# Per-engine step orders for eight transformer turns, with ln and exp of a batch as separate steps

## What was changed

The loops are gone: all eight turns are written out for every engine, semaphore targets become constants, and the three parameter tiles with their copies are gone (activations read the table of parameters of all turns). Each engine gets its own list. A prime means again that the step is done one pass later, so now the steps from D to G run in the pass of the next turn on TensorE, and ScalarE switches between the two passes at another place than TensorE. Ln and exp of a batch become the steps S and s, which can stand apart. E waits for the second-to-last W of its own list, and the loads of weights wait for the last step of the kind. The batches are taken in another order, and the steps M0 and M1 stand between the last A and the first B.

```diff
-        ORDER = """Te F3' A0 A1 f3' A2 G3' S0 Pa A3 S1 V0 S2 V1 X0 S3 V2 V3 Tg Pf B0 M0 B1 C0 Pq M1
-            c0 C1 B2 D0 E0 c1 D1 C2 W0 E1 c2 B3 F0 D2 M2 W1 C3 E2 f0 G0 W2 c3 D3 F1 f1 E3 F2
-            W3 G1 f2 M3 G2""".split()
+        PE_ORDER = """D0' X0 C1' C2' E0' D1' W0' E1' F0' D2' W1' C3' G0' E2' F1' D3' W2' E3' F2' W3' G1' A0 F3' G2' A2 G3'
+            A1 A3 M0 M1 B0 B3 C0 B1 M3 B2 M2""".split()
+        ACT_ORDER = """D2' X0 W1' G0' E2' D3' W2' E3' W3' Te G1' A0 G2' A2 A1 G3' S0 S2 A3 S1 s1 s2 s0 S3 s3 Tg B0 B3 B1 B2
+            D0 E0 D1 W0 E1""".split()
+        DVE_ORDER = """F3' A0 f3' A2 S0 S2 A1 S1 A3 S3 V0 V3 M0 V2 V1 M1 C0 c0 C1 c1 M3 C2 c2 F0 M2 f0 C3 c3 F1 f1 F2 f2""".split()
+        POOL_ORDER = """F3' B0 B3 C0 B1 B2 C1 C2 W0 F0 W1 C3 F1 W2 F2 W3""".split()
+
+        def walk(order):
+            marked = [(o.rstrip("'"), o.count("'")) for o in order]
+            turns = NL + max(late for _, late in marked)
+            return [(t - late, o) for t in range(turns) for o, late in marked if 0 <= t - late < NL]
...
-        def turns(eng, walk):
-            walk(0)
-            with eng.Fori(1, NL) as t:
-                walk(t)
-            walk(NL)
...
                 def S_(t, o, b):
                     n = count(t, o)
                     act.wait_ge(s_chain, 4 * n - 2)
                     nc.scalar.activation(qv[:, b, :], qv[:, b, :], ACT.Ln, bias=ones_col[:, :],
-                                         scale=ks_eps[:, b:b + 1]).then_inc(r_up, 1)
-                    act.wait_ge(r_up, 2 * n - 1)
+                                         scale=ks_eps[:, b:b + 1]).then_inc(ln_up, 1)
+
+                def inverse(t, o, b):
+                    act.wait_ge(ln_up, count(t, f"S{b}"))
                     nc.scalar.activation(qv[:, b, :], qv[:, b, :], ACT.Exp, scale=-1.0).then_inc(r_up, 1)
...
-                    nc.scalar.activation(g[:, odd(o, t), :], pG, ACT.Gelu_apprx_tanh, bias=pcol(name)).then_inc(g_up, 1)
+                    nc.scalar.activation(g[:, odd(o, t), :], pG, ACT.Gelu_apprx_tanh, bias=pcol(name, t)).then_inc(g_up, 1)
...
-                    first = [e for e in ORDER if e[0] == "E"]
-                    j = first.index(o) - 2
-                    wait(act, g_mm, count(t + j // B, "W" + first[j][1:]))
+                    if n > 2:
+                        t2, e2 = [x for x in PE_STEPS if x[1][0] == "E"][n - 3]
+                        act.wait_ge(g_mm, count(t2, "W" + e2[1]))
...
-                def P_(t, o):
...
-                turns(dve, walk)
+                dve.wait_ge(misc_up, 1)
+                for t, o in DVE_STEPS:
```

More of the change, by code:

```diff
@@ L115, in layer0 @@
         par_rows = sb("par_rows", [NL * NPAR, D])
[L116 to L119, removed]
+        par = sb("par", [P, NL, NPAR])
         ksum = sb("ksum", [P, B])
@@ L147, in layer0 @@
             eq_up ek_up r_up g_up h_up x_up
-            em_up a_up kk_up kv_up s_chain v_up stat_up veps_up pq_up pa_up pf_up z_up moe_up y_up rstd_up
+            em_up a_up kk_up kv_up s_chain v_up stat_up veps_up ln_up z_up moe_up y_up rstd_up
             fin_T fin_up""".split()
@@ L154, in layer0 @@
          eq_up, ek_up, r_up, g_up, h_up, x_up,
-         em_up, a_up, kk_up, kv_up, s_chain, v_up, stat_up, veps_up, pq_up, pa_up, pf_up, z_up, moe_up, y_up, rstd_up,
+         em_up, a_up, kk_up, kv_up, s_chain, v_up, stat_up, veps_up, ln_up, z_up, moe_up, y_up, rstd_up,
          fin_T, fin_up) = (s[n] for n in names)
@@ L164, in tiles @@
             return bank.rearrange("p (t d) -> p t d", t=TB)
-        ORDER = """Te F3' A0 A1 f3' A2 G3' S0 Pa A3 S1 V0 S2 V1 X0 S3 V2 V3 Tg Pf B0 M0 B1 C0 Pq M1
-            c0 C1 B2 D0 E0 c1 D1 C2 W0 E1 c2 B3 F0 D2 M2 W1 C3 E2 f0 G0 W2 c3 D3 F1 f1 E3 F2
-            W3 G1 f2 M3 G2""".split()
[L174 to L190, removed]
-        def count(t, step):
-            if isinstance(t, int) and (t < 0 or t == 0 and step in LATE):
-                return 0
-            return before(t, step, KINDS[step[0]]) + 1
+        PE_ORDER = """D0' X0 C1' C2' E0' D1' W0' E1' F0' D2' W1' C3' G0' E2' F1' D3' W2' E3' F2' W3' G1' A0 F3' G2' A2 G3'
+            A1 A3 M0 M1 B0 B3 C0 B1 M3 B2 M2""".split()
@@ new lines, in layer0, with ranks @@
+        PE_STEPS, ACT_STEPS, DVE_STEPS, POOL_STEPS = (walk(o) for o in (PE_ORDER, ACT_ORDER, DVE_ORDER, POOL_ORDER))
+        def ranks(steps, letters):
+            return {s: n + 1 for n, s in enumerate(x for x in steps if x[1][0] in letters)}
+        COUNT = {}
+        for letters in ("A", "BW", "CF", "DG", "E", "M", "X"):
+            COUNT.update(ranks(PE_STEPS, letters))
+        for letters in ("S", "V", "cf"):
+            COUNT.update(ranks(DVE_STEPS, letters))
+        COUNT.update(ranks(ACT_STEPS, "s"))
@@ new lines, in layer0 @@
+        for letters, engines in (("A", (ACT_STEPS, DVE_STEPS)), ("BW", (ACT_STEPS, POOL_STEPS)), ("CF", (DVE_STEPS, POOL_STEPS)),
+                                 ("DG", (ACT_STEPS,)), ("E", (ACT_STEPS,)), ("M", (DVE_STEPS,)), ("S", (ACT_STEPS,))):
+            for steps in engines:
+                assert all(COUNT[x] == n for x, n in ranks(steps, letters).items())
+        for t in range(NL):
+            for b in range(B):
+                assert COUNT[t, f"C{b}"] == COUNT[t, f"D{b}"] == COUNT[t, f"c{b}"]
+                assert COUNT[t, f"F{b}"] == COUNT[t, f"G{b}"] == COUNT[t, f"f{b}"]
@@ L197, in odd, with before, first_of, all_of @@
+        def count(t, step):
+            return COUNT[t, step]
+        def before(t, step, letter):
+            return sum(o[0] == letter for _, o in PE_STEPS[:PE_STEPS.index((t, step))])
+        def first_of(t, step):
+            return (t, step) == [x for x in PE_STEPS if x[0] == t and x[1][0] == step[0]][0]
+        def all_of(t, letter):
+            return max(COUNT[t, f"{letter}{b}"] for b in range(B))
         def odd(step, t):
-            return (count(t if isinstance(t, int) else NL // 2, step) - 1) % 2
+            return (count(t, step) - 1) % 2
@@ L200, in fellow @@
         def fellow(t, step, letter):
[L201 to L205, removed]
+            return count(t, letter + step[1])
         def block_before(t, letter, b):
-            step = f"{letter}{b}"
-            return count(t - 1, step) if step in ORDER else count(t, step + "'")
+            return count(t - 1, f"{letter}{b}") if t else 0
@@ L213, in wait, with pcol @@
                 eng.wait_ge(sem, n)
-        def pcol(name):
+        def pcol(name, t):
             j = PAR.index(name)
-            return (par_qkv if j < 3 else par_attn if j < 6 else par_ffn)[:, j % 3:j % 3 + 1]
-        def turns(eng, walk):
-            walk(0)
-            with eng.Fori(1, NL) as t:
-                walk(t)
-            walk(NL)
+            return par[:, t, j:j + 1]
         with nc.Block() as block:
@@ L256, in _ @@
                     load_rest(0, part)
-                with sp.Fori(1, NL) as l:
+                for l in range(1, NL):
                     sp.wait_ge(wet_mm, l)
                     load_rest(l, "we")
-                    sp.wait_ge(v_mm, count(l - 1, "A3"))
+                    sp.wait_ge(v_mm, all_of(l - 1, "A"))
                     load_qkv(l)
-                    sp.wait_ge(g_mm, count(l - 1, "B3"))
+                    sp.wait_ge(g_mm, all_of(l - 1, "B"))
                     load_rest(l, "wo")
-                    sp.wait_ge(h_mm, block_before(l, "E", 3) * FC)
+                    sp.wait_ge(h_mm, all_of(l - 1, "E") * FC)
                     load_rest(l, "w1")
-                    sp.wait_ge(g_mm, block_before(l, "W", 3))
+                    sp.wait_ge(g_mm, all_of(l - 1, "W"))
                     load_rest(l, "w2")
@@ L310, in norm_ @@
                     nc.gpsimd.tensor_tensor(rstd[:, r], veps[:, r], minus_half[:, r], ALU.pow).then_inc(rstd_up, 1)
[L312 to L319, removed]
+                for t, o in POOL_STEPS:
+                    if o[0] in "BW":
+                        add_(t, o, int(o[1]))
+                    if o[0] in "CF":
+                        norm_(t, o, int(o[1]))
                 pool.wait_ge(moe_up, NL * TB)
@@ L371, in A_ @@
                     n = count(t, o)
-                    if b == 0:
+                    if first_of(t, o):
                         pe.wait_ge(qkv_ld, t * 48 + 48)
-                    pe.wait_ge(x_up, block_before(t, "G", b) + 2 * B if not isinstance(t, int) else 2 * b + 2)
+                    pe.wait_ge(x_up, block_before(t, "G", b) + 2 * B if t else 2 * b + 2)
                     wait(pe, eq_up, n - 1)
@@ L434, in W_ @@
                 def W_(t, o, b):
-                    if b == 0:
+                    if first_of(t, o):
                         pe.wait_ge(w2_ld, t * 16 + 16)
                     wait(pe, g_up, count(t, o) - 1)
-                    e = "E" + o[1:]
+                    e = f"E{b}"
                     for c in range(FC):
@@ L442, in W_ @@
                     mm.then_inc(g_mm, 1)
[L444 to L462, removed]
```

(136 more changed lines are left out.)

## The computation

```python
for i in range(8):                       # x: 4 batches x 512 tokens x 128 features, float32
    residual = x
    Q = elu(x @ Wq[i] + bq[i]) + 1
    K = elu(x @ Wk[i] + bk[i]) + 1
    value = x @ Wv[i] + bv[i]
    KV = sum over tokens of K * value;   Ksum = sum over tokens of K
    V = Q * KV / (Q * Ksum + 1e-6)
    x = layernorm(gelu(V @ Wo[i] + bo[i]) + residual) * ln1_s[i] + ln1_b[i]
    residual = x
    x = layernorm(gelu(gelu(x @ W1[i] + b1[i]) @ W2[i] + b2[i]) + residual) * ln2_s[i] + ln2_b[i]
```

## The kernel as it stood

| | before |
|---|---|
| time, median of 3 runs | 1788.2 us (1786.24 to 1793.98) |
| time of the profiled execution | 1787.39 us |
| span of the profiled execution | 1785.6 us |
| TensorE matmul busy | 1537.8 us (86%) |
| VectorE busy | 1090.9 us (61%) |
| ScalarE busy | 989.8 us (55%) |
| GpSimd busy | 247.3 us (14%) |
| mean granted TensorE clock | 0.948 |
| TensorE busy in 300 to 380 us / 900 to 1785 us | 63.19 of 80 us / 804.39 of 885 us |

### Profiler output for the unedited kernel

One profiled execution on the slowest core, in us unless ns is written; L12 is line 12 of the kernel. 1 busy time (PEld: TensorE's weight loads), 2 busy tenths in 40 slices (PEclk: granted clock), 3 DMA queues, 4 the chain that ended last, 5 costly groups with the idle time before them and its releaser, 6 DMA issues.

```text
span 1785.6 us, 25891 instructions
## 1 busy us (share of the span) xinstructions
PE 1537.8 (86%) x8234; PEld 943.4 (53%) x8234; DVE 1090.9 (61%) x3744; ACT 989.8 (55%) x2172; POOL 247.3 (14%) x231
## 2 busy tenths in 40 slices
PE   5798797877978859898999999999999969999896
PEld 4344343433434444666666666566666646666563
DVE  4565656656566565566665566556556665757574
ACT  1555545545455421566565566566556645757573
POOL 1122131221322251600000000000000270000000
PEclk9898898988989867899999999999999989999998
DMA  1000000000000020100000100000000110000000
GB/s 44 6 14 8 18 13 6 13 7 18 13 6 13 0 75 20 38 6 1 21 19 14 32 20 16 25 24 19 25 22 11 30 33 1 11 1 1 8 7 12
DMA packets 38278, 30.00 MB, mean 17 GB/s; under 512 B 4638, under 2 KB 36161, under 8 KB 38048
## 3 DMA queue, kind: packets, MB, share of 16 engines
q1 hardware_dynamic: 36128, 25.16, 4.6%
q0 software_dynamic: 2048, 3.52, 0.7%
HBM read 20.94 MB, written 8.40 MB: 16 GB/s over the span
## 4 chain that ended last, share of the span: by engine, by line
PE 38%; ACT 12%; DVE 8%; issue 3%; DVEq 0%
PE bank L1385 5%; PE bank L1318 5%; PE bank L1413 4%; PE bank L1404 4%; PE bank L1343 4%; ACT probT L1527 4%; PE bank L1310 3%; PE bank L1356 3%; ACT rows L1522 2%; PE bank L1449 2%; PE bank L1424 2%; ACT own_qc L1496 2%; PE bank L1305 2%; PE bank L1393 2%; DVE rows L1626 1%
## 5 line engine op out<-in xcount | busy, mean ns | idle before, releaser
L1404 PE MATMUL bank<-ident,rows 128*128 128x128 f32 x640 | 117.2, 281 | 49.8 <-ACT probT L1527 38.7
L1385 PE MATMUL bank<-look,term 128*128 128x512 f32 (+3 forms) x512 | 158.5, 442 | 1.1 <-DVE rows L1626 1.1
L1527 ACT ACTIVATE probT<-bank 128x128 f32<-128x128 f32 (+3 forms) x256 | 111.1, 434 | 81.3 <-PE bank L1404 74.9
L1626 DVE SCALAR_TENSOR_TENSOR rows<-rows,bank 128x512 f32<-128x512 f32 (+1 forms) x192 | 111.2, 593 | 71.9 <-ACT rows L1515 71.9
L1522 ACT ACTIVATE rows<-rows,low 128x384 f32<-128x384 f32 (+3 forms) x256 | 143.3, 560 | 3.4 <-DVE low L1634 2.6
L431 PE MATMUL bank<-x,w 128*128 128x512 f32 x256 | 130.4, 646 | 12.7 <-ACT x L525 12.7
L706 DVE BATCH_NORM_STATS2 stats<-bank 128x6 f32<-128x128 f32 x256 | 57.0, 285 | 134.1 <-PE bank L414 134.1
L1515 ACT ACTIVATE rows<-bank 128x512 f32<-128x512 f32 (+1 forms) x192 | 94.0, 525 | 69.6 <-PE bank L1393 69.0
L1634 DVE CUSTOM_DVE_ANT_0 rows<-rows,bank 128x384 f32<-128x384 f32 (+3 forms) x256 | 116.5, 482 | 5.1 <-PE bank L1372 0.5
L538 ACT ACTIVATE h<-bank,par_ffn 128x512 f32<-128x512 f32 x128 | 88.0, 688 | 56.9 <-PE bank L431 56.6
L441 PE MATMUL bank<-h,w 128*128 128x512 f32 x256 | 115.2, 592 | 0.0
(11 more groups left out here) (261 smaller groups left out, 3560.7 us busy)
## 6 DMA issues: line engine op xcount, KB each, us to landing
w<-in_L_attn_W SPq DMA_DIRECT2D x16, 256.0 KB, 2.8
wqkv<-in_L_attn_W_qkv SPq DMA_DIRECT2D x48, 64.0 KB
slots_in<-zeros SPq DMA_DIRECT2D x1, 2568.0 KB, 7.7
slot_rows<-slots_in SPq DMA_DIRECT2D x16, 160.5 KB
slots_out<-res SPq DMA_DIRECT2D x16, 160.5 KB
wgate<-in_L_ffn_w_gate SPq DMA_DIRECT2D x16, 88.0 KB, 2.7
wup<-in_L_ffn_w_up SPq DMA_DIRECT2D x16, 88.0 KB, 8.3
x_tok<-in_L_attn_x SPq DMA_DIRECT2D x4, 256.0 KB, 3.8
```

The lines of the kernel that those rows point to most:

```text
L1385: pe.matmul(su_bank[h][:, cols(I)], term[:, h, blk(I)], look[:, h, I, 0:(I + 1) * P], start=(I == ROUNDS[R][0]), stop=False)
L1404: mm = pe.transpose(turn[:, blk(K)], round_rows(u, ROUND_OF[I], h)[:, LEFT[I] + K * P:LEFT[I] + (K + 1) * P], ident[:, :])
L1527: nc.scalar.activation(probT[:, h, 0:I + 1, blk(I)], turn[:, 0:(I + 1) * P].rearrange("p (k i) -> p k i", i=P), ACT.Identity).then_inc(pt_ ...
L1626: nc.vector.scalar_tensor_tensor(out=v, in0=v, scalar=1.0, in1=su_bank[h][:, 0:WIDTH[R]], op0=ALU.add, op1=ALU.mult).then_inc(u_up, 1)
```

## On the chip

Run time went down by 3.7%.

| | before | after |
|---|---|---|
| time, median | 1787.91 us (4 runs, 1786.24 to 1793.98) | 1720.62 us (4 runs, 1718.93 to 1723.11) |
| ratio | | 0.9631, 95% interval 0.9604 to 0.9657 |
| time of the profiled execution | 1787.39 us | 1723.11 us |
| span of the profiled execution | 1785.6 us | 1720.5 us |
| TensorE matmul busy | 1537.8 us (86%) | 1515.7 us (88%) |

The kernel is 67.3 us faster. The engines do nearly the same work as before (8234 matmuls both times), so most of the time came out of waits, and a part out of TensorE's clock: the same matmuls are 22.1 us less busy. Of the kernels run later, one execution of the one with filler products ran at a granted clock of 0.576 and took 2439.88 us; it happened to be the profiled one, so that kernel is judged by its other ten times and no trace of it is shown.

What follows compares the result with a forecast made beforehand. TensorE bounds a turn's last 39.5 us, a ScalarE-VectorE chain the 34.3 us before. A turn of 66.5 us, 7 less, over seven repeats gives 1788 - 50 = 1738 us; less a little gain, 1742 us, range 1722 to 1768.

Steps and rivals of the forecast that it cites:

- writing them out is worth little: All eight turns: writing out the loops removes three small copies and register waits, said to be worth little, without a figure.
- the exp stretch: From the exp table load to the first gelu after Wo: forecast 21 to 23 us instead of 25.5.
- the layernorm chain: From the first gelu after Wo to the first W1 product: forecast to stay at about 8.8 us.
- The reason given: Before the second ln: ScalarE, idle 2.62 us, would wait less with first ln steps earlier and exps not tied to them.
- The move of TensorE work into the gaps: Work put into TensorE's gaps: about 5 us of TensorE work fewer in the two stretches outside the exp one together.
- The sum of a turn: One turn of 73.8 us: forecast to take about 66.5 us, 7 us less.
- The ends: First fill and last drain: hardly change, the last turn having nothing to overlap; only seven repeats counted, 50 us.
- The discount: Off the 50 us gain, for waits at the head of a list: forecast 1742 us instead of 1738.
- the wait by which the forecast said that the kernel could become slower: ScalarE or VectorE held in rigid lists by a late input: 2 us more per turn, about 1804 us; slower, chance 0.05.
- The slower W1 product after the gaps: First W1 product: TensorE works more slowly after the gaps, 5.39 us there; no gain was put on it.

Runs made afterwards that it cites:

- the one with filler products: The kernel before with loops written out and its old list, plus four more Wo products in TensorE's gap before the first Wo product: 1780.90 us, ratio 0.9969.

## Looking back

### Why the prediction was right in its direction and wrong in its size

The direction and the place were right: the kernel was forecast to become 46 us faster (1742 us, range 1722 to 1768) by steps moved into TensorE's gaps in each of the eight turns of layer 0, and it became 67.3 us faster there (1720.62 us), just outside the range. By the interval of the ratio the time lies between 1717 and 1727 us. The engines' work stayed the same within 1.5%.

The main cause of the measured outcome is the order of the steps in the four lists. With the loops written out but all engines on the old list the kernel took 1781.6 us, ratio 0.9974; with the new lists 1720.6 us, ratio 0.9631. That is 61 us of the 67. The cause was not the loops themselves: the forecast that writing them out is worth little holds, with 4.6 us.

A turn has three stretches: the exp stretch, from the load of ScalarE's exp table to the first gelu after Wo; the layernorm chain, from there to the first W1 product; and the full stretch after it, in which TensorE is busy nearly all the time. The numbers are from one turn of each profile, at 341 to 415 us of the execution before and 306 to 372 us after.

The exp stretch was sized right. It was forecast to shrink from 25.5 to 21 to 23 us, and it measured 22.5. The reason given was also right: with VectorE's small sums put back behind the next batch's large operations and each exp behind its ln, ScalarE and VectorE wait for each other in turn (1.96, 2.29 and 2.63 us), and the kernel took 1763.3 us. Keeping ln and exp together but the small sums early gave 1737.9 us, which is 22 us more than the new lists on the same scale, where the former is 44 us more. With the turn's first projection put back behind the steps of the second layernorm that it had passed, the kernel took 1735.3 us, 18 us more.

The move of TensorE work into the gaps was right in its place, and its size came out partly by luck. About 5 us of TensorE work fewer were forecast for the two other stretches together. Their time did fall by 5.4 us, from 48.33 to 42.97. But the work in them fell by 2.6 us only, from 43.25 to 40.68: the full stretch lost 5.1 us of it and 6.1 us of its length, and 2.5 us went under the layernorm chain, where they cost little time. Of the 5.1 us, 1.5 are the first W1 product, which ran in 3.85 us instead of 5.39, and for that the forecast had no price. With the expert products put back among the W1 and W2 products the kernel took 1753.2 us, 31 us more. The layernorm chain was said to stay at 8.8 us, and it took 9.6: VectorE starts the first statistics 0.5 us after their input is there, behind the sums of an expert product that was moved, and a transpose group stands ahead of the first W1 product.

Three steps that turned these terms into the total failed, all to the same side.

- The sum of a turn. Its terms were 2.5 to 4.5 us for the exp stretch and 5 us for the rest, so about 8.5 us, but the prediction wrote 66.5 us for a turn, "7 us less". Measured are 8.27 us (73.96 to 65.69 us in the mean). Over seven periods this slip is 9 us.
- The ends. The prediction counted seven repeats and said that first fill and last drain hardly change, "as the last turn has nothing to overlap". But much of the gain comes from gaps inside a turn, and the first and the last turn have them as well. The first turn gave 4.05 us up to the load of the gelu table, with no turn before it to overlap, and the last 3.26 us after that load: 7.3 us that were counted as nothing.
- The discount. It took off 4 us for waits at the head of a list. Such a wait exists (TensorE idles 1.83 us in the turn at 306 us until ScalarE has written the input of the second projection), but the turn with it is still 8.27 us shorter. This is also the wait by which the forecast said that the kernel could become slower, and it did not.

Together the three are 20 us, nearly the whole distance of 21 us from 1742 to 1720.6.

The slower W1 product after the gaps (5.39 us) stood in the prediction without a price of its own. It is in four of the eight turns before and in none after, so by an estimate it is worth 4 x 1.5 = 6 us of the 67. Before, the granted clock of the three stretches was 0.87, 1.00 and 0.96; after, 1.00 in all three. What the clock is worth in all stays open. Four products added into the old list's gap raised the mean clock from about 0.95 to 0.96 and left the time where it was (ratio 0.9969 beside 0.9974), but they may themselves have delayed the Wo product behind them. But where a chain waits for TensorE right behind a gap, the clock adds to the loss: a 1.3 us longer exp stretch cost 2.4 us a turn when the gap ahead of the first expert product went from 0.84 to 2.16 us (with ln and exp kept together): the two Wo products behind it then took 1.91 and 2.04 us instead of 1.10, and the first gelu waited 0.83 us for its input after its table was loaded. The Trainium skill, page "TensorE: Matmul & The Clock Gate", section "What's actually happening", states that the throttled level is the default and that activity releases it; the traces agree, as the first Wo product took 2.05 us behind 4.37 us without work, with the expert products taken away from there, and 1.10 us right behind them.

### What to carry to other kernels

Where engines work in order through fixed lists and hand each batch back and forth, look for small operations that another engine waits for and that stand behind large ones: five operations of about 0.15 us in the wrong place, together with an exp tied to its ln, were the largest piece here (44 us when put back; the exp alone 22 us). Work that nothing waits for, as the expert products, belongs into the bounding engine's gaps, not into its full stretch; look then at what follows it on the other engines, as the sums of such a product held back the layernorm by 0.5 us here. When summing up such a gain, add the terms again before writing the total, and count every turn whose gaps are filled, the first and the last too.

### What the runs showed of the hardware

A gap's price can be larger than the gap. TensorE's granted clock was 1.00 in the three stretches of one turn of the changed kernel. With ln and exp kept together, after gaps of 2.16 and 1.34 us with one expert product between them the stretch that followed ran at 0.71, so partly at the lower of its two levels, 1.2 instead of 2.4 GHz. The second expert product took 2.04 us there and the Wo products 1.91 and 2.04, where with gaps of 0.84 and 1.34 us they took 1.13 and 1.10. The idle time grew by 1.3 us and the turn by 2.4. But the same gaps do not always leave the clock where it is: in two of the eight turns of the changed kernel the first Wo product took 1.91 us after gaps of 0.84 and 1.34 us, as in this one:

```profile
389.27 1.13 PE L401 MATMUL bank<-weT,xnT 128*128 128x128 f32 x8 [0.84 <-issue]
391.74 1.63 PE L401 MATMUL bank<-weT,xnT 128*128 128x128 f32 x8 [1.34 <-issue]
393.16 1.91 PE L410 MATMUL bank<-qv,wo 128*128 128x512 f32 x2
```

A hardware loop cost little: seven passes written out, with three copies a turn removed, gave 0.26% of the time (interval 0.14 to 0.38%).
